# All 64 rows of each half in the score and attention products, and fewer products of ones

## The chip, the cores and the metric

The kernel runs on the 8 cores of one Trainium2 chip, two dies of four cores. Every core does the same work on its own four of the 32 batches, with the weights repeated. The metric is the device time of one execution, in microseconds, of the slowest core. A core has five engines that matter here: TensorE (PE, matrix products), VectorE (DVE), ScalarE (ACT), GpSimd (POOL) and SyncE (SP), which here issues all transfers (DMA).

## The reference

x is (32, 375, 128). Three blocks follow one another. This change touches the attention of the first.

```
qkv = x @ qkv_w + qkv_b                       # 8 heads of 16
scores = einsum('bhnd,bhmd->bhnm', q, k) / 4
M = max(scores, -1) - mean(scores, -1)
top = the 93 rows of the 375 with the largest M, for each batch and head
attn = softmax(scores in the chosen rows, -1e9 in all others)
out = attn @ v;  x = layernorm(x + out @ out_w + out_b)
x = layernorm(x + ffn(x))                     # 512 hidden, gelu
x = layernorm(elu(maxpool(conv3(x))))         # 375 -> 188 rows
h = x + distance_attention(layernorm(x))
h = h + mixture(layernorm(h))                 # 8 experts, 2 chosen for each token
```

A row that is not chosen has equal scores, so its result is the mean of the values.

## The kernel before

**Parts.** Queries and keys are wanted nearly exactly, while the products run in the type fp32r. So each is split into a rounded part and the rest, and the products with a selecting matrix (line 494, four for a pair of heads) put the parts of a pair of heads on the partitions of one "stack" `stacks[b // 2][:, b % 2, p, n]`: n is 0 for queries and 1 for keys, head 0 of the pair in rows 0 to 47 of the 128 and head 1 in rows 64 to 111 (K3 = 48, HALF = 64). Rows 48 and 112 (SHIFT = 48) hold the shift. ScalarE copies both stacks out of PSUM in one instruction of 752 columns (line 828) and adds a bias that is 1 in rows 48 and 112 and 0 elsewhere.

**Scores (s).** A unit is a pair of heads and 125 of the 375 rows, 12 for each batch. TensorE makes two products of 48 rows into two banks (line 510), VectorE takes both maxima (line 1065). Two sets of banks alternate, so unit n waits for the maxima of unit n - 2.

**Selection (c).** It is made twice, c0 for batches 0 and 1, c1 for 2 and 3. TensorE turns the maxima (522), VectorE copies them out (1073), and then come 12 rounds (r0 to r11) of an 8-largest search and a replacement (1078, 1082), each waiting for the one before. A mask follows, and TensorE turns it (534). Beside the rounds ScalarE negates the maxima (838), and SP stores them in DRAM (420) and loads them into rows 48 and 112 of the query stacks (425). The key stacks keep their ones there, so the product of both subtracts each row's largest score.

**Attention (f).** T products (562, two of 49 rows) give shifted scores turned, with keys on partitions. ScalarE takes the exponential (854). V products (575, eight instructions) multiply them with the values, four heads at a time. For batches 0 and 1 a T product has one set of banks and waits for the exponential before it. E copies the sums out (861).

**The rest.** Division (d: D0 and D1 divide the two halves of heads, U turns, O projects, N0 and N1 normalise), the feed-forward part, convolution and second attention (k), routing (g) and experts (m).

**Order.** Each engine runs a list of words in ORDERS, written out in full. A word such as s2 runs the next step of stage s for batch 2 on that engine. Many steps are empty on an engine: of k's first five steps on VectorE none does anything (apart from one small preparation at the start of k0). Engines wait for each other by semaphores only, and each does its own instructions strictly in the order of its list.

**Products of ones.** `keep_warm` multiplies a 128 x 128 block of ones with 376 columns of ones into a bank that is written over next. Its result isn't used. Four such products run ahead of the first turning (WARM = 4). WARM_ROUNDS names rounds of a selection with one, WARM_UNITS score units of a batch, WARM_T T products of a batch, each ahead of the step named:

```
WARM_UNITS = ((),(),(2,6,10),(2,6,10))
WARM_ROUNDS = ((1,3,5,7,9,11),())
WARM_T = ((0,4,8),(0,4,8),(),())
```

Of the kernel before, what the change touches and what calls it, by code (L numbers as in the profile page):

```python
# [7 lines left out]
ACT = mybir.ActivationFunctionType  # L8
# [8 lines left out]
BG = B // G  # L17
# [42 lines left out]
WARM_UNITS = ((),(),(2,6,10),(2,6,10))  # L60
WARM_ROUNDS = ((1,3,5,7,9,11),())
WARM_T = ((0,4,8),(0,4,8),(),())
# [48 lines left out]
    "DVE":  # L111
# [28 lines left out]
def shape_constants():  # L140

    k = np.zeros((128, 1), np.float32)
    k[[SHIFT, HALF + SHIFT]] = 1.0
    return k
# [14 lines left out]
def audio_tower(nc, a, out):  # L159
    with ExitStack() as ctx:  # L160
# [25 lines left out]
        one_col = sb("ones_of_shifts", [128, 1])  # L186
# [128 lines left out]
        s_one = sem("s_ones_of_shifts")  # L315
        s_xb = sem("s_output_bias_added")
# [61 lines left out]
        def _(sp):  # L378
# [4 lines left out]
            sp.dma_start(one_col[:], a["consts"]).then_inc(s_one, 16)  # L383
# [32 lines left out]
            def choose(g):  # L416
                first, end = CHOICES[g]
                of_heads = shift_dram[g].rearrange("(b p j) n -> j b p n", b=end - first, p=HP)
                sp.wait_ge(T["negated"], g + 1)
                sp.dma_start(shift_dram[g], neg[0:H * (end - first)].bitcast(F32)).then_inc(T["shifts_stored"], 16)  # L420
                sp.wait_ge(T["shifts_stored"], 16 * (g + 1))
                sp.wait_ge(A["stack"], HP * end)
                for j in range(2):
                    row = HALF * j + SHIFT
                    sp.dma_start(stacks[g][row:row + 1, :, :, 0, 0:N].bitcast(F32), of_heads[j:j + 1]).then_inc(T["shifts"], 16)
                yield
# [5 lines left out]
        def _(pe):  # L432
# [66 lines left out]
            def scores(b):  # L499
                for unit in range(UNITS):  # L500
                    n = UNITS * b + unit
                    if n >= 2:
                        pe.wait_ge(A["maxed"], n - 1)
                    p, t = divmod(unit, NT)
                    pe.wait_ge(A["stack"], HP * b + p + 1)
                    if unit in WARM_UNITS[b]:
                        keep_warm(score_banks(n))
                    for j in range(2):
                        rows = slice(HALF * j, HALF * j + K3)
                        last = mm(ps[0:TP, score_banks(n) + j, 0:NE], stack_of(b, p, 0)[rows, TP * t:TP * t + TP],  # L510
                                  stack_of(b, p, 1)[rows, :], start=True, stop=True)
                    last.then_inc(A["scores"], 1)
                    yield
# [24 lines left out]
            def attention(b):  # L538
# [8 lines left out]
                def T_(u):  # L547
                    j, k = divmod(u, 2)
                    q, t = divmod(j, NT)
                    if u == 0:  # L550
                        pe.wait_ge(T["shifts"], 32 * (CHOICE_OF[b] + 1))
                        if b == 0:
                            pe.wait_ge(A["stack"], HP * B)
# [6 lines left out]
                    for i in range(2):  # L560
                        rows = slice(HALF * i, HALF * i + SHIFT + 1)
# [218 lines left out]
        def _(act):  # L780
# [42 lines left out]
            def stack(b):  # L823
                if b == 0:
                    act.wait_ge(s_one, 16)
                for p in range(HP):
                    act.wait_ge(A["pair"], HP * b + p + 1)
                    fn(stacks[b // BG][:, b % BG, p], ps[:, STACK_BANKS[0]:STACK_BANKS[1] + 1, 0:NE], ACT.Identity,  # L828
                       bias=one_col[:]).then_inc(A["stack"], 1)
                    yield  # L830
# [512 lines left out]
```

## Time and profile before

| | us |
|---|---|
| median of 3 runs | 270.69 (269.79 to 270.99) |
| the profiled execution | 270.68 |
| its span on the slowest core, core 0 | 268.8 |
| spans of the eight cores | 266.2 to 268.8 |
| TensorE busy (share of the span) | 249.9 (93%) |
| VectorE busy | 170.5 (63%) |
| ScalarE busy | 162.9 (61%) |
| GpSimd busy | 31.1 (12%) |

The span runs from the first to the last instruction of a core; the time of an execution has a little more around it. Times in rows are microseconds from the start of the core's span unless marked ns. PE is TensorE's products, PEld its weight loads, which overlap them; SPq is SP's issuing of a transfer. A product in full fp32 is two instructions, and an engine can be "busy" in several pipelined instructions at once, which count once. The granted clock is given as a share of 2.4 GHz: 1.00 is the high level, 0.50 would be the low one of 1.2 GHz, and values between are stretches that hold some of each. "idle before" names the time for which an engine had nothing to do ahead of an instruction, and who ended it.

### The profile page before, as it was taken

To read this page: it belongs to the slowest core of one execution; us is meant where nothing else is said; L and a number is where in the kernel's file an instruction comes from. 1 tells how busy PE (TensorE), PEld (TensorE's weight loads), DVE (VectorE), ACT (ScalarE), POOL (GpSimd) and SP (SyncE) were. 2 spreads that over 40 slices of the span, in tenths; PEclk is the share of its full clock that TensorE was granted. 3 is DMA by queue.
4 is the path that set the end of the run, shared out by engine and by line. 5 is a ranking of instruction groups with operands and counts; after the bars stand their busy time and mean duration, and the time that the engine had idled before them with its cause. 6 is when DMAs were issued, how large, how long until landed. Compare 5 with 4: busy or idle time off the path is not lost.

```text
span 268.8 us, 4244 instructions; the slowest of 8 cores (266.2 to 268.8 us)
## 1 busy us (share of the span) xinstructions
PE 249.9 (93%) x1468; PEld 179.4 (67%) x1468; DVE 170.5 (63%) x516; ACT 162.9 (61%) x357; POOL 31.1 (12%) x57
## 2 busy tenths in 40 slices
PE   8799997989999688998999899999999999999991
PEld 4465765434444334434764697689899999999991
DVE  1278879998897997551687763658766554532331
ACT  2786675444456566596798468665665565556550
POOL 8140100001002001113022210202011001000000
PEclk9999999999999998899999999999999999999998
DMA  4459950000000000000000032000060005041000
GB/s 110 113 129 261 268 120 8 2 0 0 2 0 0 2 7 1 0 2 0 0 1 4 1 27 91 0 2 0 1 126 8 0 3 115 14 73 59 0 4 14
DMA packets 11037, 10.56 MB, mean 39 GB/s; under 512 B 3292, under 2 KB 7688, under 8 KB 11016
## 3 DMA queue, kind: packets, MB, share of 16 engines
q1 hardware_dynamic: 11016, 10.29, 15.8%
q8 instruction: 12, 0.20, 0.3%
q14 instruction: 9, 0.07, 0.1%
HBM read 9.83 MB, written 0.46 MB: 38 GB/s over the span
## 4 chain that ended last, share of the span: by engine, by line
PE 74%; DVE 14%; ACT 8%; issue 2%; POOL 0%; ACTq 0%; POOLq 0%
PE ps L751 15%; PE ps L737 15%; DVE choose_work L1082 5%; PE ps L510 5%; PE ps L439 4%; DVE top_v L1078 4%; PE ps L656 4%; PE ps L494 4%; ACT ex L854 3%; PE ps L575 3%; PE ps L635 3%; PE ps L562 3%; PE ps L639 3%; DVE maxes L1065 2%; PE ps L704 1%
## 5 line engine op out<-in xcount | busy, mean ns | idle before, releaser
L961 ACT ACTIVATE moe_hidden<-ps,mb 128x188 f32<-128x188 f32 x128 | 45.6, 413 | 27.4 <-PE ps L737 27.4
L737 PE MATMUL ps<-h2nT,mw 128*128 128x188 f32 x256 | 51.4, 324 | 0.0
L751 PE MATMUL ps<-moe_hidden,mw 128*128 128x188 f32 x256 | 51.0, 324 | 0.0
L1065 DVE TENSOR_REDUCE maxes<-ps 125x2 f32<-125x750 f32 x48 | 43.4, 934 | 11.8 <-PE ps L510 11.3
L854 ACT ACTIVATE ex<-ps 125x750 f32<-125x750 f32 x48 | 37.2, 799 | 20.9 <-PE ps L562 20.7
L737 PEld LDWEIGHTS ps<-h2nT,mw 128*128 128x128 f32 x256 | 42.2, 190 | 0.5
L751 PEld LDWEIGHTS ps<-moe_hidden,mw 128*128 128x128 f32 x256 | 41.9, 190 | 0.7 <-DVE moeT L1273 0.2
L1005 POOL TENSOR_TENSOR rstd<-veps,mhalf 94x2 f32<-94x2 f32 (+1 forms) x20 | 15.3, 769 | 134.7 <-DVE veps L1109 134.7
L1273 DVE SCALAR_TENSOR_TENSOR gated<-ps,mb,gate_bc 128x188 f32<-128x188 f32 x28 | 11.5, 411 | 19.7 <-PE ps L751 19.1
L439 PE MATMUL ps<-ones_f 128*128 128x376 f32 x44 | 21.1, 578 | 1.5 <-POOL ones_f L982 1.2
L575 PE MATMUL ps<-ex,v 125*32 125x375 f32 x192 | 19.8, 490 | 0.1
L891 ACT ACTIVATE hT<-ps,b 128x375 f32<-128x375 f32 x16 | 9.2, 573 | 12.6 <-PE ps L635 12.5
L635 PE MATMUL ps<-x1c,w 128*128 128x375 f32 x32 | 14.0, 518 | 2.9 <-ACT hT L891 2.8
L439 PEld LDWEIGHTS ps<-ones_f 128*128 128x128 f32 x44 | 8.2, 214 | 7.5 <-issue 4.2
L639 PE MATMUL ps<-hT,w 128*128 128x375 f32 x32 | 11.0, 484 | 1.3 <-ACT hT L891 1.3
L1078 DVE MAX8 top_v<-choose_work 16x8 f32<-16x375 f32 x22 | 11.8, 537 | 0.5
L1082 DVE MATCH_REPLACE8 choose_work<-top_v,choose_work 16x375 f32<-16x375 f32 x22 | 11.5, 521 | 0.0
L1277 DVE TENSOR_TENSOR moeT<-moeT,gated 128x188 f32<-128x188 f32 x28 | 9.9, 354 | 1.0
L562 PE MATMUL ps<-stacks_of_first_group 49*125 49x376 f32 x48 | 9.6, 397 | 0.8 <-ACT ex L854 0.5
L656 PE MATMUL ps<-hT,conv_w 128*128 128x375 f32 x24 | 10.1, 567 | 0.2 <-ACT hT L902 0.2
L828 ACT ACTIVATE stacks_of_first_group<-ps,ones_of_shifts 128x752 fp32r<-128x752 f32 x8 | 7.1, 885 | 5.0 <-PE ps L494 5.0
L510 PE MATMUL ps<-stacks_of_second_group 48*125 48x376 f32 x48 | 9.6, 403 | 0.5 <-DVE maxes L1065 0.5
(193 smaller groups left out, 376.4 us busy)
## 6 DMA issues: line engine op xcount, KB each, us to landing
mw<-in_W SPq DMA_DIRECT2D x1, 2048.0 KB, 11.0
gate_bc<-gate_scratch SPq DMA_DIRECT2D x4, 376.0 KB, 6.3
gate_bc<-gate_scratch SPq DMA_DIRECT2D x4, 282.0 KB, 5.8
x<-in_x SPq DMA_DIRECT2D x4, 187.5 KB
w<-in_ffn_w SPq DMA_DIRECT2D x2, 256.0 KB, 3.3
gate_bc<-gate_scratch SPq DMA_DIRECT2D x4, 94.0 KB, 4.7
out<-h SPq DMA_DIRECT2D x4, 94.0 KB
stacking_loaded<-in_stacking SPq DMA_DIRECT2D x1, 256.0 KB, 5.3
```

The lines of the kernel that those rows point to most:

```text
L439: mm(ps[:, bank, 0:NE], ones_f[:, 0:128], ones_f[:], start=True, stop=True)
L510: last = mm(ps[0:TP, score_banks(n) + j, 0:NE], stack_of(b, p, 0)[rows, TP * t:TP * t + TP], stack_of(b, p, 1)[rows, :], start=True, stop= ...
L575: last = mm(ps[32 * i:32 * i + 32, 4, 0:N], v4[b][0:TP, t, QH * q + i, :], ex[0:TP, j % EX, i, 0:N], start=(t == 0), stop=(t == NT - 1))
L635: mm(ps[:, banks[f % len(banks)], 0:N], w1[:, 128 * f:128 * f + 128], x1T[w], start=True, stop=True).then_inc(W[f"f{f}"], 1)
L656: last = mm(ps[:, X, 0:N], cw[:, k, :], x2p[w][:, k:k + N], start=(k == 1), stop=(k == 2))
L737: last = mm(ps[:, ring_bank(done), NB * k:NB * k + NB], mw1[:, e, 128 * f:128 * f + 128], h2nT[b][:], start=True, stop=True)
L751: last = mm(ps[:, output_bank(b, e), 0:NB], mw2[:, e, f, :], mh[e % 2][:, f, :], start=(f == 0), stop=(f == NF - 1))
L854: fn(ex[0:TP, j % EX, 2 * k:2 * k + 2, 0:N], ps[0:TP, turned_banks(b, u):turned_banks(b, u) + 2, 0:N], ACT.Exp, scale=1.0 / float(np.sqrt( ...
L961: fn(mh[e % 2][:, f, :], ps[:, ring_bank(2 * done + half), NB * k:NB * k + NB], ACT.Relu, bias=mb1[:, NF * e + f:NF * e + f + 1]).then_inc ...
L1065: vv.tensor_reduce(maxes[0:TP, t, b, 2 * p:2 * p + 2], ps[0:TP, bank:bank + 2, 0:N], AX.X, ALU.max).then_inc(A["maxed"], 1)
L1078: single(vv.max(top_v[rows], src[rows]))
L1082: single(vv.match_replace(dst[rows], top_v[rows], src[rows], -BIG))
```

## The change

- The score products and the T products use all 64 rows of each half. The ones in rows 48 and 112 would then enter the scores, so the stack's copy out of PSUM has no bias any more; all rows past 47 of a half are zero when the scores are made.
- The constant is now a row of 375 ones. ScalarE rounds it once (ahead of the first stack of batch 1), and in each selection SP waits until all maxima of the group are there and writes the row by two transfers (one for row 48, one for row 112) into the key stacks of the group. They stand ahead of the wait for the negated maxima. TensorE waits for 64 counts for each group instead of 32.
- WARM_UNITS and WARM_T are emptied: 12 products of ones go. WARM_ROUNDS and WARM are as before.
- The lists of POOL and DVE are written anew; those of SP, PE and ACT are as they were. Leaving out words whose step is empty, POOL's list is the same. DVE's differs by exchanges of neighbours: rounds 9 and 10 of c0 come before the maxima of score units 3 and 4 of batch 2; D0, D1 and N1 of batch 0 come after the maxima of units 2, 5 and 10 of batch 3; in c1, round 10 and k0's moments come before D0 of batch 1, and k0's elu part before N0 of batch 1; and some exchanges between k, g and m later on.

The two lists are cut in the diff to their first lines.

```diff
--- before.py
+++ after.py
@@ -57,9 +57,9 @@
 WARM_TURN = (0, 0, 0, 0)
 WARM_V = (0, 0, 0, 0)
 WARM_PAIR = ((), (), (), ())
-WARM_UNITS = ((),(),(2,6,10),(2,6,10))
+WARM_UNITS = ((),(),(),())
 WARM_ROUNDS = ((1,3,5,7,9,11),())
-WARM_T = ((0,4,8),(0,4,8),(),())
+WARM_T = ((),(),(),())
 
 P_ID, P_W, P_BQ, P_END = 0, 128, 128 + 3 * C, 129 + 3 * C
 
@@ -104,21 +104,21 @@
     "POOL":
-    "k0 k0 d0 d0 d0 d0 d0 d0 d1 k0 k0 k0 k0 k0 d1 k1 k1 k1 k0 k2 k1 k2 k1 k2 k2 d1 d1 k0 k0 d1 k1 k0 k3 k0 d1 k0 d2 "
+    "d0 k0 k0 k1 d0 d0 d0 k2 d0 k0 k1 k0 k0 d0 k0 k1 d1 k1 k3 d1 k1 k0 k0 k0 k0 k1 k0 k2 d1 d1 d1 k0 k2 k0 d1 k2 d2 "
...
     "DVE":
-    "s0 s0 s0 k1 s0 s0 s0 s0 s0 s0 s0 s0 s0 s1 s1 s1 s1 s1 s1 s1 s1 s1 s1 s1 s1 k0 k0 k0 s2 c0 c0 c0 c0 c0 c0 c0 c0 "
-    "c0 s2 k2 s2 c0 s2 c0 s2 k1 c0 s2 s2 s2 s2 c0 c0 s2 s2 s2 s3 m0 s3 d0 s3 c0 s3 s3 d0 d0 s3 d0 k1 s3 s3 k0 s3 k2 "
+    "s0 s0 s0 s0 s0 s0 s0 s0 s0 s0 s0 s0 s1 s1 s1 s1 s1 s1 s1 s1 s1 s1 s1 s1 k0 k0 s2 c0 k0 k1 c0 k2 c0 c0 k0 c0 c0 "
+    "m0 c0 c0 c0 s2 s2 k0 c0 c0 s2 c0 s2 s2 s2 s2 s2 c0 c0 s2 s2 s2 k1 s3 s3 k1 s3 d0 s3 s3 s3 d0 k3 s3 s3 d0 k2 m0 "
...
@@ -139,9 +139,7 @@
 
 def shape_constants():
 
-    k = np.zeros((128, 1), np.float32)
-    k[[SHIFT, HALF + SHIFT]] = 1.0
-    return k
+    return np.ones((1, N), np.float32)
 
 
 def stacking():
@@ -183,7 +181,8 @@
         moeT = sb("moeT", [128, NB])
         gated = sb("gated", [128, NB])
         gateT = [sb(f"gateT{b}", [E, NB]) for b in range(B)]
-        one_col = sb("ones_of_shifts", [128, 1])
+        one_row = sb("ones_of_shifts", [1, N])
+        one_rounded = sb("rounded_ones_of_shifts", [1, N], F32R)
         bv_col = sb("bv_col", [128, 1])
         bo_bc = sb("bo_bc", [128, C])
         wo = sb("wo", [128, C])
@@ -313,6 +312,7 @@
         s_lam_done = sem("s_lambda_scales")
         s_end = sem("s_zero_columns")
         s_one = sem("s_ones_of_shifts")
+        s_one_r = sem("s_rounded_ones")
         s_xb = sem("s_output_bias_added")
         A = {n: sem("A_" + n) for n in
              "x_turned xT xneg xcT q_proj k_proj v_proj q_hi k_hi v q_rem k_rem q_lo k_lo pair stack scores maxed".split()}
@@ -380,7 +380,7 @@
             sp.dma_start(early[:, 0:P_W], a["early"][:, 0:P_W]).then_inc(s_id, 16)
             sp.dma_start(early[:, P_W:], a["early"][:, P_W:]).then_inc(s_w0, 16)
             sp.dma_start(sel_f[:], a["stacking"]).then_inc(s_stk, 16)
-            sp.dma_start(one_col[:], a["consts"]).then_inc(s_one, 16)
+            sp.dma_start(one_row[:], a["consts"]).then_inc(s_one, 16)
             for b in range(1, B):
                 sp.dma_start(x[0:TP, b], xd[b]).then_inc(s_x[b], 16)
             for dst, src in const_loads:
@@ -416,10 +416,16 @@
             def choose(g):
                 first, end = CHOICES[g]
                 of_heads = shift_dram[g].rearrange("(b p j) n -> j b p n", b=end - first, p=HP)
+                sp.wait_ge(A["maxed"], UNITS * end)
+                if g == 0:
+                    sp.wait_ge(s_one_r, 1)
+                for j in range(2):
+                    row = HALF * j + SHIFT
+                    sp.dma_start(stacks[g][row:row + 1, :, :, 1, 0:N].rearrange("o b p n -> o (b p) n").bitcast(F32),
+                                 one_rounded[:, None, :].to_broadcast([1, BG * HP, N]).bitcast(F32)).then_inc(T["shifts"], 16)
                 sp.wait_ge(T["negated"], g + 1)
                 sp.dma_start(shift_dram[g], neg[0:H * (end - first)].bitcast(F32)).then_inc(T["shifts_stored"], 16)
                 sp.wait_ge(T["shifts_stored"], 16 * (g + 1))
-                sp.wait_ge(A["stack"], HP * end)
                 for j in range(2):
                     row = HALF * j + SHIFT
                     sp.dma_start(stacks[g][row:row + 1, :, :, 0, 0:N].bitcast(F32), of_heads[j:j + 1]).then_inc(T["shifts"], 16)
@@ -506,7 +512,7 @@
                     if unit in WARM_UNITS[b]:
                         keep_warm(score_banks(n))
                     for j in range(2):
-                        rows = slice(HALF * j, HALF * j + K3)
+                        rows = slice(HALF * j, HALF * j + HALF)
                         last = mm(ps[0:TP, score_banks(n) + j, 0:NE], stack_of(b, p, 0)[rows, TP * t:TP * t + TP],
                                   stack_of(b, p, 1)[rows, :], start=True, stop=True)
                     last.then_inc(A["scores"], 1)
@@ -548,7 +554,7 @@
                     j, k = divmod(u, 2)
                     q, t = divmod(j, NT)
                     if u == 0:
-                        pe.wait_ge(T["shifts"], 32 * (CHOICE_OF[b] + 1))
+                        pe.wait_ge(T["shifts"], 64 * (CHOICE_OF[b] + 1))
                         if b == 0:
                             pe.wait_ge(A["stack"], HP * B)
                     if u == 1 and b == BG:
@@ -558,7 +564,7 @@
                     if u in WARM_T[b]:
                         keep_warm(turned_banks(b, u))
                     for i in range(2):
-                        rows = slice(HALF * i, HALF * i + SHIFT + 1)
+                        rows = slice(HALF * i, HALF * i + HALF)
                         last = mm(ps[0:TP, turned_banks(b, u) + i, 0:NE], stack_of(b, 2 * q + k, 1)[rows, TP * t:TP * t + TP],
                                   stack_of(b, 2 * q + k, 0)[rows, :], start=True, stop=True)
                     last.then_inc(W["st"], 1)
@@ -821,12 +827,12 @@
                 yield
 
             def stack(b):
-                if b == 0:
+                if b == 1:
                     act.wait_ge(s_one, 16)
+                    fn(one_rounded[:], one_row[:], ACT.Copy).then_inc(s_one_r, 1)
                 for p in range(HP):
                     act.wait_ge(A["pair"], HP * b + p + 1)
-                    fn(stacks[b // BG][:, b % BG, p], ps[:, STACK_BANKS[0]:STACK_BANKS[1] + 1, 0:NE], ACT.Identity,
-                       bias=one_col[:]).then_inc(A["stack"], 1)
+                    fn(stacks[b // BG][:, b % BG, p], ps[:, STACK_BANKS[0]:STACK_BANKS[1] + 1, 0:NE], ACT.Copy).then_inc(A["stack"], 1)
                     yield
 
             def choose(g):
```

## Rows read from the trace of the kernel before

**Rows 1.** Cores: span and mean granted clock of each.
```profile
core 0: 268.8 us, clock 0.989
core 1: 267.6 us, clock 0.998
```
**Rows 2.** The page, part 4: shares of the chain that ended last.
```profile
PE 74%; DVE 14%; ACT 8%; issue 2%; POOL 0%; ACTq 0%; POOLq 0%
```
**Rows 3.** The chain in order of time, core 0: start, us, what.
```profile
58.71 0.95 DVE maxes L1065
...
63.57 0.83 PE ps L439 x2
...
98.17 0.53 DVE choose_work L1082
```
**Rows 4.** Stages of core 0: length, busy us (instructions) by engine, clock, DMA.
```profile
41.50:62.40 20.90, 18.06 (x84) 8.65 (x86) 19.97 (x44) 10.17 (x13) 0.00 (x0) 1.00 0.02 3
64.00:85.10 21.10, 20.20 (x131) 9.69 (x129) 18.00 (x34) 10.00 (x16) 2.52 (x3) 1.00 0.00 1
```
**Rows 5.** Timeline of TensorE, core 0: products of ones, value products.
```profile
48.73 0.79 PE L439 MATMUL ps<-ones_f 128*128 128x376 f32 x2
...
55.40 0.84 PE L575 MATMUL ps<-ex,v 125*32 125x375 f32 x8
...
60.06 0.84 PE L575 MATMUL ps<-ex,v 125*32 125x375 f32 x8
...
87.47 0.80 PE L439 MATMUL ps<-ones_f 128*128 128x376 f32 x2
```
**Rows 6.** Waits of VectorE, core 0, 64 to 85.1 us: total, times, longest.
```profile
DVE maxes L1065 <- PE ps L510: 2.4, 5, 0.9
DVE recip_sums L1130 <- PE ps L596: 0.2, 1, 0.2
```
**Rows 7.** Groups by line and shape, core 0: busy us, mean ns, idle before.
```profile
L510 PE MATMUL ps<-stacks_of_second_group 48*125 48x376 f32 x48 | 9.6, 403 | 0.5 <-DVE maxes L1065 0.5
...
L494 PE MATMUL ps<-q_part,stacking 128*128 128x376 f32 x16 | 5.2, 407 | 0.7 <-ACT k_part L814 0.7
```
**Rows 8.** Timeline of ScalarE, core 0, 8 to 10.5 us.
```profile
8.75 0.57 ACT L805 ACTIVATE q_part<-ps,early 128x376 fp32r<-128x376 f32 x1 [0.28 <-PE ps L462]
9.46 0.48 ACT L808 ACTIVATE k_part<-ps 128x376 fp32r<-128x376 f32 x1
```
**Rows 9.** Timeline of core 0, 42 to 51 us: transfers, first turned-score product.
```profile
42.58 0.35 SPq L420 DMA_DIRECT2D shift_scratch<-negated_rows  x1
...
44.11 1.41 SPq L425 DMA_DIRECT2D stacks_of_first_group<-shift_scratch  x2
...
50.77 0.43 PE L562 MATMUL ps<-stacks_of_first_group 49*125 49x376 f32 x2
```
**Rows 10.** Timeline of TensorE, core 0, 100 to 110 us.
```profile
100.27 1.80 PE L575 MATMUL ps<-ex,v 125*32 125x375 f32 x16
...
104.30 0.61 PE L562 MATMUL ps<-stacks_of_second_group 49*125 49x376 f32 x4
...
105.70 3.81 PE L656 MATMUL ps<-hT,conv_w 128*128 128x375 f32 x6 [0.20 <-ACT hT L902]
```
**Rows 11.** Stages of core 0 (first line) and core 3; clock third from end.
```profile
105.00:110.00 5.00, 4.80 (x15) 2.99 (x15) 1.01 (x4) 2.95 (x7) 0.00 (x0) 0.66 0.00 0
...
100.00:105.00 5.00, 4.80 (x26) 2.74 (x23) 3.64 (x15) 1.92 (x4) 0.85 (x1) 0.52 0.01 2
105.00:110.00 5.00, 5.00 (x29) 3.09 (x25) 1.79 (x7) 3.51 (x8) 0.00 (x0) 0.80 0.00 0
```
**Rows 12.** Timeline of TensorE, core 1, the same place.
```profile
105.85 2.13 PE L656 MATMUL ps<-hT,conv_w 128*128 128x375 f32 x6 [0.21 <-ACT hT L902]
```
**Rows 13.** Timeline of TensorE, core 3, the same place.
```profile
99.18 2.42 PE L575 MATMUL ps<-ex,v 125*32 125x375 f32 x16
...
104.34 0.99 PE L562 MATMUL ps<-stacks_of_second_group 49*125 49x376 f32 x4
```

20 rows, old and new, of the table ORDERS are left out of this document.

## The prediction

> **What bounds the kernel now.** I read the cores first. The slowest core takes 268.8 us, core 1, whose clock never falls before the last stage, 267.6 [rows 1]. The profiled execution is 270.68 us, so 1.88 us lie outside the span, and it stands at the median of the runs (270.69); sums are made on 270.68.
>
> The page gives TensorE 74% of the chain that ended last [rows 2]. That is an average over stages. In the chain, piece by piece, the last wait changes hands. From 41.6 to 59.7 us the chain is VectorE alone: rounds of the first selection with score maxima between them. From 59.7 to 85.6 it runs on TensorE, and products of ones are pieces of it. From 86.1 to 98.7 it is VectorE again (second selection), and behind the first convolution at 105.7 nearly all TensorE to the end [rows 3]. The stage table says how full each is: VectorE 19.97 of 20.90 us in the first, 18.00 of 21.10 in the second [rows 4].
>
> **The twelve products of ones.** Two instructions make one product. Twelve go, the first at 48.73 us, the last at 87.47; the four ahead of the first turning and six in the rounds stay. One is a piece of 0.83 us in the chain [rows 3, 5], so 12 x 0.83 = 10.0 us of TensorE.
> - Four (48.73 to 57.72) stand in the VectorE stage. VectorE was without gaps there, so 0; with that cover gone each would be worth 0.83.
> - Seven (the first at 63.57) stand in the stage whose chain TensorE holds: 7 x 0.83 = 5.8 us (an eighth, at 61.4, belongs to the rounds and stays). VectorE caps this. It waited for scores 2.4 us in 5 waits and 0.2 us for turned averages, in all 2.6 [rows 6]; its remaining work must be done before the last maxima are turned. I walked the order written for TensorE through the stage: the first maxima after 64 come without the 0.86 us wait; an exponential of 0.80 us and a turning of averages still hold back one score unit near 73 by 0.6 us; after that VectorE is full. By the walk the second division of the first batch finds its turned averages at 72.7 instead of 73.9, and the last maxima end at 83.0 instead of 85.0. So 2.6 - 0.6 = 2.0 us. Bounds: 1.2 (three places held back like that) and 2.6.
> - One (87.47) stands beside the second selection, VectorE's stage: 0.
> What gets free goes on whole: the second selection, the chain to the first convolution and then TensorE's own stage all start 2.0 us earlier.
>
> **64 rows instead of 48 and 49.** 192 products change. A product of 48 rows takes 403 ns, one of 128 rows and the same 376 columns 407 [rows 7]. 64 lie between: at most 192 x 0.001 = 0.2 us over all, on the path or not; I take 0, bounds -0.1 and +0.2.
>
> **The stack's copy without a bias.** No row shows it; the nearest are a copy of 376 columns at 0.48 us and one with a bias at 0.57 [rows 8]. Sixteen times 0.09 = 1.4 us of ScalarE. Bounds 0 and the whole 1.4; I take 0.1, nearer 0, because five of the sixteen copies stand in VectorE's stage and the chain before 41 us is TensorE's products.
>
> **Ones by DMA.** One more ScalarE copy, of a row of 375 columns (bounds 0 and the 0.48 us of the copy of 376 [rows 8]), falls into waits that ScalarE has for the pairs' products: 0. On SP two transfers per group now stand ahead of the negated rows' store. The two like them took 1.41 us to issue from 44.11; begun when the last maxima are there, at 41.57, they end at 43.0, and the store, before at 42.58, goes out 0.4 us later [rows 9]. Queued behind it: the two loads of shifts, and for them waits the first turned-score product at 50.77 (some 1.6 us earlier without two products of ones). Loads issued by 46.0 leave 3 us, and the store took 1.53 from its issue to the loads that waited for it: hidden, 0; if not, only ScalarE's exponentials start late. In the second group the ones leave long before the negation, so nothing is queued behind them. The wider wait on SP (all maxima) comes before the negation anyway.
>
> **VectorE's and GpSimd's orders.** Counting only words that do work, GpSimd's order is unchanged; VectorE exchanges neighbours of the same stage (a round before a score unit, a division after it). Same work, 0. The nearest danger is the second batch's first division, now behind one round and the moments: its turning by TensorE follows on the value products that end near 102.07 [rows 10], and both would be ready within 0.1 us of where they are today. Bounds -0.2 and +0.3 us.
>
> **The clock.** The granted clock is at the high level (2.4 GHz) from the start-up products on, except that core 0 shows 0.66 in 105 to 110 us and core 3 0.52 in 100 to 105, i.e. time at 1.2 GHz [rows 11]. What TensorE did before it by the order: pairs of 49 rows, turnings and averages with waits between, and value products now and then. There core 0 took 3.81 us for the convolution and core 1 at the high clock 2.13: a fall costs 1.7 us where TensorE sets the end [rows 10, 12]. Such a thin stretch arises anew where products of ones go: between the value products at 55.40 and 60.06 only pairs are left [rows 5], and again around 72 to 77. The fall comes at another time on core 3 than on core 0 and not before the end on core 1 [rows 11, 12], so its place is partly chance, and among eight cores I expect some to fall in the new stretches. In VectorE's stages part of the 1.7 us is covered: bounds 0 and 1.7, I take 0.6, nearer the covered end, because VectorE stays the bound. 64 rows instead of 48 put a third more rows to work in just these products; no row shows whether the clock heeds that.
> The Trainium skill (TensorE: Matmul & The Clock Gate, Part 1) has the low clock as the default, which activity releases, and its Part 4 says that transposes do not count as busy the same way. The trace agrees: core 0 fell behind a stretch in which the order has two sets of turnings, one on each side of the products at 104.30 [rows 10]. This rule speaks against the change, which takes activity away; taken alone it would give the last rival below, 274.6 us, where the sum by rows gives 269.2.
>
> **Sum.** 270.68 - 2.0 (products) - 0.1 (copy) + 0.6 (a new fall, partly covered) = 269.2 us. The late fall of before is left in it: some core still passes the thin stretch before the convolution.
>
> **Rivals.**
> - *No new fall, the late one stays*: 270.68 - 2.1 = 268.6. For it: more rows, and the stage gets denser as it gets shorter. 0.25.
> - *No fall at all*: the slowest core is then one like core 1, 1.2 us below core 0: 267.4. For it: if rows count, the late stretch profits too. Against it: that stretch has only about ten such pairs and much turning. 0.10.
> - *Forecast*: one new fall on the core that ends last, 269.2. 0.32.
> - *Two new falls, uncovered*: 270.68 - 2.1 + 2 x 1.0 = 270.6, no measurable change. 1.0 is what a value product (doubled from 0.77 us) and a pair of scores (+0.2) add ahead of VectorE's next unit. 0.15.
> - *The clock stays low for most of 60 to 85 us (slower).* Place: the second stage. At the low clock four 49-row products took 0.99 us instead of 0.61 and sixteen value instructions 2.42 instead of 1.80, though the first of these ran before the fall [rows 10, 13]. Some 24 pairs x 0.2 + 7 value products x 0.7 + 2 for turnings and projections = 12 us more; TensorE without its six products there has 21.1 - 20.2 + 5.0 = 6 us to spare [rows 4]; so +6 - 2.1 = 274.6. It decides from about 7 us at the low clock within the stage on; with half of it, 272.5. For it: core 3 stayed low for 6.8 us by its shares (0.52 over 5 us and 0.80 over 5 us: 4.8 + 2.0) [rows 11]. Against it: value products return every 2 to 6 us. 0.18.
>
> Within 0.5% (1.35 us, about what a measurement of this kernel tells from no change) lies 269.3 to 272.0. Faster: 0.25 + 0.10 less 0.03 for the lower bound of the gain, and half of the forecast, 0.16: 0.48. Same: the other half, 0.12 of the two falls and 0.03: 0.31. Slower: the last rival and 0.03 of the one before it: 0.21. Range 267.0 to 272.6: the two best cases with their bounds and the mild half of the slow one; it leaves out 0.2. The forecast's own range is 268.5 to 270.3.
>
> **What the profile after would show.** (1) Ten products of ones left, none behind 62 us. (2) 41 to 60 us unchanged in length, VectorE full. (3) The last maxima turned at 83.5 instead of 85.55 us, VectorE waiting under 1 us from 64 us on. (4) 64-row products at 400 ns, the stack's copy at 0.80. (5) Convolution starting at 103.7. (6) On some cores a share below 1.00 between 55 and 80 us, where the scores wait. I am wrong if the new thin stretches are at the low clock for long, if VectorE's waits there stay at 2 us or more, or if no core falls anywhere.

## Result, and the profile after

The change makes the kernel slower: 277.84 us (median of four executions: 277.24, 277.38, 278.29 and 287.21) against 270.24 us for the kernel before on the same chip, a ratio of 1.026 with a 95% interval of 1.023 to 1.030. Here and below, an execution in which the cores of one die run at a lower granted clock than those of the other, as in the one of 287.21 us, counts in the median and not in the ratio; where twelve products are gone and the old orders kept, the falls themselves often do this, and the ratios rest on two to four executions. The forecast was 269.2 us with a range up to 272.6. The profiled execution took 277.38 us, its slowest core 275.4.

First the cores of the kernel after (span, mean granted clock), against 0.989 and 0.998 of before [rows 1].
```profile
core 0: 273.9 us, clock 0.952
core 1: 267.6 us, clock 0.975
core 2: 270.2 us, clock 0.962
core 3: 275.4 us, clock 0.944
core 4: 273.8 us, clock 0.952
core 5: 269.0 us, clock 0.962
core 6: 267.3 us, clock 0.984
core 7: 274.9 us, clock 0.947
```
All eight cores run one program, yet their spans now differ by up to 8.1 us, and the span follows the clock: the four long cores are those at 0.952 and less.

Where that clock was lost, by stretches of 10 us of core 3 (columns as in [rows 4]; the clock is the third from the end):
```profile
50.00:60.00 10.00, 6.94 (x40) 2.60 (x40) 9.73 (x19) 3.98 (x5) 0.00 (x0) 1.00 0.01 2
60.00:70.00 10.00, 10.00 (x45) 5.19 (x45) 6.38 (x11) 3.50 (x6) 0.84 (x1) 0.50 0.00 0
70.00:80.00 10.00, 8.42 (x50) 3.54 (x42) 6.16 (x13) 3.45 (x6) 0.00 (x0) 0.65 0.01 2
80.00:90.00 10.00, 8.62 (x45) 4.64 (x45) 7.59 (x19) 4.52 (x7) 1.68 (x2) 0.66 0.00 0
```
A share s over a length L means 2 x (1 - s) x L at the low level of 1.2 GHz: 10.0, 7.0 and 6.8 us, together 23.8 us between 60 and 90. In 50 to 60 us TensorE is busy for 6.94 us, VectorE for 9.73; in the next row TensorE is at 10.00 and VectorE at 6.38. So TensorE sets the pace there, and not VectorE, which the prediction had as the bound. The second stage of core 0 in the kernel after, the same window as in [rows 4]:
```profile
64.00:85.10 21.10, 18.76 (x98) 10.18 (x94) 13.00 (x22) 7.70 (x13) 0.84 (x1) 0.58 0.00 1
```
VectorE did 18.00 us of work here before, now 13.00, so 5.0 us of its work has slipped out of the window. Its waits on core 3 between 60 and 92 us (total, times, longest) beside the 2.4 of [rows 6]:
```profile
DVE maxes L1071 <- PE ps L516: 9.0, 9, 1.8
DVE choose_rows L1079 <- PE ps L528: 0.8, 1, 0.8
```
The chain of core 3 (start, us, what), the part that answers to [rows 3]:
```profile
58.90 0.44 PE ps L516 x2
59.33 0.77 PE ps L581 x8
60.10 0.61 PE ps L568 x2
60.71 0.31 PE ps L516 x2
61.02 1.55 PE ps L445 x2
...
73.81 2.66 PE ps L581 x16
...
91.11 0.43 PE ps L528 x3
```
From 60.1 us on a pair of score or turned-score products takes up to 0.61 us where the one at 58.90 took 0.44. The product of ones that the change keeps takes 1.55 us instead of 0.83, sixteen value instructions 2.66 instead of the 1.80 of [rows 10]. The last maxima are turned at 91.1 us; the prediction had 83.5, from 85.55.

### The profile page after: what moved, and what is told of

It reads as the page before. It is cut to its first block, busy times and chain, and to the rows that moved or that the text cites. A ratio compares the mean times of both kernels' runs of the same rounds, so it can differ in the third digit from the quotient of the medians.

```text
span 275.4 us, 4200 instructions; the slowest of 8 cores (267.3 to 275.4 us)
## 1 busy us (share of the span) xinstructions
PE 250.1 (91%) x1444; PEld 180.3 (65%) x1444; DVE 169.5 (62%) x516; ACT 162.3 (59%) x358; POOL 31.0 (11%) x57
## 4 chain that ended last, share of the span: by engine, by line
PE 71%; DVE 17%; ACT 6%; DMA 2%; issue 2%; POOL 0%; ACTq 0%; DVEq 0%; POOLq 0%
PE ps L757 14%; PE ps L743 13%; PE ps L516 5%; DVE choose_work L1088 5%; DVE top_v L1084 4%; PE ps L581 4%; PE ps L662 4%; PE ps L500 3%; PE ps L568 3%; PE ps L641 3%; PE ps L645 3%; DVE maxes L1071 3%; PE ps L445 2%; ACT ex L860 2%; PE ps L602 1%
## 5 line engine op out<-in xcount | busy, mean ns | idle before, releaser
L1011 POOL TENSOR_TENSOR rstd<-veps,mhalf 94x2 f32<-94x2 f32 (+1 forms) x20 | 15.2, 759 | 139.7 <-DVE veps L1115 139.7
L581 PE MATMUL ps<-ex,v 125*32 125x375 f32 x192 | 22.9, 561 | 0.1
L516 PE MATMUL ps<-stacks_of_second_group 64*125 64x376 f32 x48 | 11.8, 504 | 2.8 <-DVE maxes L1071 2.8
L568 PE MATMUL ps<-stacks_of_first_group 64*125 64x376 f32 x48 | 11.7, 484 | 2.7 <-ACT ex L860 1.7
L516 PEld LDWEIGHTS ps<-stacks_of_second_group 64*125 64x125 f32 x48 | 6.0, 249 | 10.9 <-DVE maxes L1071 8.3
L568 PEld LDWEIGHTS ps<-stacks_of_first_group 64*125 64x125 f32 x48 | 5.5, 226 | 10.3 <-ACT ex L860 8.5
L445 PE MATMUL ps<-ones_f 128*128 128x376 f32 x20 | 10.8, 659 | 1.2 <-POOL ones_f L988 1.2
```

The source lines that it names most:

```text
L568: last = mm(ps[0:TP, turned_banks(b, u) + i, 0:NE], stack_of(b, 2 * q + k, 1)[rows, TP * t:TP * t + TP], stack_of(b, 2 * q + k, 0)[rows, : ...
L581: last = mm(ps[32 * i:32 * i + 32, 4, 0:N], v4[b][0:TP, t, QH * q + i, :], ex[0:TP, j % EX, i, 0:N], start=(t == 0), stop=(t == NT - 1))
```

## The experiments

Every time below is a median; "before" is the kernel before, run between them on the same chip (270.58 to 270.76 us). One theory (A) was that the missing products let the clock fall and that this is all; another (B) that something else in the change (rows, ones by DMA, the copy, the orders) costs time at the high clock too; a third (C) that the rows matter to the clock.

**All twelve products back in the kernel after.**
```diff
-WARM_UNITS = ((),(),(),())
+WARM_UNITS = ((),(),(2,6,10),(2,6,10))
-WARM_T = ((),(),(),())
+WARM_T = ((0,4,8),(0,4,8),(),())
```


> The changed kernel with its twelve products of ones put back where they were (64 rows, ones by transfer, copy without bias and new orders stay). Theory 1 (the loss is the low clock between 55 and 92 us, brought by the removal alone): no fall between 55 and 90 us, 270.2 us, within 0.7 of the kernel before. Theory 2 (64 rows, the transfers or the new orders slow the kernel themselves): 274 us or more, with VectorE's waits where the rows differ.

Measured: 271.98 us, ratio 1.0055 (1.0036 to 1.0074). So 5.9 us hang on the products (277.84 less 271.98), and no core is below 1.00 between 55 and 90 us. But it isn't the kernel before: 1.4 us remain against the 270.58 us of before, at a high clock (seven cores at 0.993 to 0.999 with 267.1 to 268.4 us). Theory A explains the most, B the rest.

**The kernel before with nothing but the twelve products removed.** The same two lines, emptied in the kernel before.

> The kernel before with nothing changed but the twelve products of ones taken out: 48 and 49 rows, ones by the bias, old orders. Theory 1, rows do nothing for the clock: the same falls as in the changed kernel, 277.8 us plus or minus 1.5. Theory 3, more rows hold the clock up in part: more and longer falls here than in the changed kernel, 280 us or more. Theory 2 (the loss is not from the removal): 268 to 272 us.

Measured: 281.64 us (five of six between 280.96 and 282.44), ratio 1.042 (1.039 to 1.046). The removal alone is 3.8 us worse than the whole change. Cores 0 and 4 by the shares of the granted clock, 60 to 80 and 80 to 100 us:
```profile
60.00:80.00 20.00, 19.27 (x88) 8.48 (x89) 12.27 (x21) 6.74 (x10) 0.84 (x1) 0.50 0.00 0
...
80.00:100.00 20.00, 18.22 (x72) 7.75 (x70) 14.80 (x35) 10.24 (x14) 1.68 (x2) 0.50 0.00 0
```
The first row is core 0, low for the whole 20 us; the second is core 4, low for the whole of the next 20. Something else in the change makes the low stretches shorter.

**Only the first four of the twelve back in the kernel after.** These stand in VectorE's stage, where the prediction gave them a worth of nothing.
```diff
-WARM_UNITS = ((),(),(),())
+WARM_UNITS = ((),(),(2,6),())
-WARM_T = ((),(),(),())
+WARM_T = ((0,4),(),(),())
```


> The changed kernel with only the first four of the twelve products back (score units 2 and 6 of batch 2, turned products 0 and 4 of batch 0), which stand in the first selection's stage, where VectorE is the bound. Theory 1: the fall near 60 us goes, those near 77 to 81 and 91 us stay; 272 to 275 us. If the falls near 60 us cost nothing because VectorE covers them: no change from 277.8. If one fall brings the next and the second stage holds by itself: 268.6 us.

Measured: 271.60 us, ratio 1.0037 (1.0022 to 1.0053). Four pairs of instructions that nobody waited for give back 6.2 us. No core is low near 60 us any more; every core has two low stretches later instead, one behind 70 us and one behind 90. Cores 0 and 1, 60 to 80 us:
```profile
60.00:80.00 20.00, 17.14 (x118) 8.73 (x118) 17.36 (x36) 9.86 (x15) 1.70 (x3) 0.91 0.00 1
60.00:80.00 20.00, 17.20 (x120) 9.10 (x120) 17.26 (x30) 9.82 (x15) 0.84 (x1) 0.87 0.00 1
```
0.91 and 0.87 are 3.6 and 5.2 us at the low clock, and VectorE still does 17.3 us of work in the window. Core 0 turns the last maxima at 83.75 us, about where the prediction put it (83.5), so a fall of 3.6 us is covered there. Core 1, low for 7.0 us until 90, turns them at 85.88: some 2 us are not. Beyond 90 us both are low for 6.6 to 6.8 us more, and from that turning to the convolution core 0 takes 21.93 us, where core 1 of before took 20.15. So the prediction's 0.6 us fits one short fall in the second stage, and nothing longer.

**Two products more in the kernel before,** ahead of turned scores in the stage that leads up to the convolution, where the late fall of before lies [rows 11].
```diff
-WARM_T = ((0,4,8),(0,4,8),(),())
+WARM_T = ((0,4,8),(0,4,8,10),(0,),())
```


> The kernel before with two products of ones more, ahead of turned product 10 of batch 1 (near 98 us) and 0 of batch 2 (near 102 us), where TensorE waits for VectorE and ScalarE. Theory 1 (a fall before the convolution costs the slowest core 1.7 us, and a product in a wait costs nothing): no fall between 96 and 110 us on any core, 269.0 us, 1.2 below the kernel before. Rival (the products delay the turning they stand before): 270.2 to 271.8 us.

Measured: 269.89 us, ratio 0.9980 (0.9965 to 0.9994), all cores at 0.994 to 0.998, and none below the high clock before 260 us. It is a small gain by adding work, 0.7 us and not the 1.2 expected: on cores that don't fall, the second batch's last normalization starts 25.76 us after the second selection's copy of the rows, and in before 25.38, so 0.4 us of the products' own time shows.

**Rows, ones by DMA and the copy, with the old orders and all twelve products.** This is the kernel of the first experiment with the orders of VectorE and GpSimd as before.

> This is the kernel before with 64 rows, the ones by DMA and the copy without a bias; its twelve products and its old orders of VectorE and GpSimd stay. With the new orders the same kernel took 271.98 us, 1.4 us above the kernel before. Theory A (the new orders cost it, since they put a division's steps and two rounds one place later): 270.3 to 270.8, no difference from before, and no score unit or turning starts over 0.5 us later than before. Theory B (rows, ones by DMA or the copy cost it): 271.7 to 272.2, as with the new orders. Theory C (by the prediction's sum, rows and copy a gain of 0.1 and orders at nothing): 270.3 in both kernels, which the run with the new orders already contradicts.

Measured: 269.62 us, ratio 0.9968 (0.9954 to 0.9983); one of the eight executions took 1231.8 us, with spans of 474.8 to 1229.8 us at a clock of 1.00, for which no cause was found, and is left out of the ratio. With the new orders it was 271.98: the orders cost 2.36 us, though they hold the same work. Against before, rows, ones by DMA and copy give 1.0 us. Cores that don't fall are as long as those of before (265.5 to 267.5 us at 0.995 to 0.999, against 265.7 to 267.9); what is gone, in four of the other seven executions, is any core at 0.980 to 0.989 before the last stage, and with it the core of 268.7 to 268.9 us that sets the end in thirteen of fourteen executions of before. The gain is the late fall of before, not the copy.

**The kernel after with the old orders.** No product of the twelve is in it.

> This is the kernel after with the old orders of VectorE and GpSimd; no product of ones of the twelve is in it. Two readings follow. Against the kernel after (277.8 us): if the new orders cost 1.4 us and the low clock does not cover it, 276.4; if the end is set by TensorE at the low clock, they are worth nothing here, 277.8. Against the removal alone with 48 and 49 rows (281.6 us, cores at the low clock for 27 to 51 us in all): if the 64 rows hold the clock up in part (theory: rows are heeded), low stretches of 17 to 27 us in all on the slow cores and 276 to 278; if rows are not heeded and the new orders made the difference, 281 to 282 and low stretches of 40 us or more.

Measured: 274.17 us, ratio 1.0136 (1.0103 to 1.0169). Without the products the old orders are worth 3.7 us, and this is 7.5 us below the removal with 48 and 49 rows. It is also some 2 us less than either reading had expected. Two of its cores:
```profile
core 0: 270.9 us, clock 0.956
...
core 3: 264.5 us, clock 0.992
```
Core 3 shows what the change was worth where the clock held: it is low for 3.4 us around 60 us and then not before 260. Its second stage, and its waits between 61 and 92 us (of the 1.5 us, 0.6 lie in the window of [rows 6]):
```profile
64.00:85.10 21.10, 17.78 (x134) 8.85 (x132) 19.16 (x38) 12.43 (x19) 2.52 (x3) 1.00 0.01 2
```
```profile
DVE maxes L1071 <- PE ps L516: 1.5, 3, 0.9
DVE choose_rows L1079 <- PE ps L528: 0.6, 1, 0.6
DVE recip_sums L1136 <- PE ps L602: 0.2, 1, 0.2
```
And the last maxima turned, core 3 and then core 0 of the same execution:
```profile
82.98 0.49 PE L528 MATMUL ps<-early,maxes 125*16 125x125 f32 x3 [0.39 <-DVE maxes L1071]
```
```profile
89.26 0.49 PE L528 MATMUL ps<-early,maxes 125*16 125x125 f32 x3 [0.19 <-DVE maxes L1071]
```
Cores differ by up to 1.5 us at this place: in before they turn at 84.23 to 85.70 us (mean 85.0), here the four cores that were low for at most 3.4 us by then at 82.82 to 83.64 (mean 83.1). The 2.0 us of the sum were there, measured as 1.9. Core 0 of the same program passes the place 6.3 us after core 3.

**The same, with the rows at 48 and 49 again.** Ones by DMA, the copy without a bias and the old orders stay.
```diff
-rows = slice(HALF * j, HALF * j + HALF)
+rows = slice(HALF * j, HALF * j + K3)
...
-rows = slice(HALF * i, HALF * i + HALF)
+rows = slice(HALF * i, HALF * i + SHIFT + 1)
```


> The same kernel with 64 rows (after with old orders) took 274.17 us, and the removal alone 281.6. This one has the rows back at 48 and 49, and keeps the ones by DMA, the copy without a bias and the old orders; none of the twelve products is in it. If it is the rows that hold the clock up: 280 to 283, with cores at the low clock for 27 us or more from 60 us on. If the ones by DMA or the copy made the difference: 274 to 275, and low stretches as with 64 rows (17 us at most).

Measured: 280.61 us (278.06 to 281.69), 6.4 us above the same kernel with 64 rows. This bears out theory C: 16 rows more (15 in the turned-score products) at the same duration hold the clock up in part. Two cores of it, 80 to 100 us, against core 3 of the kernel with 64 rows (third line):
```profile
80.00:100.00 20.00, 17.30 (x76) 7.66 (x73) 15.23 (x37) 10.43 (x14) 1.68 (x2) 0.64 0.00 1
80.00:100.00 20.00, 17.88 (x56) 7.66 (x53) 15.41 (x37) 10.48 (x15) 1.18 (x2) 0.50 0.01 1
```
```profile
80.00:100.00 20.00, 15.19 (x87) 6.43 (x79) 18.50 (x51) 12.31 (x19) 1.48 (x2) 1.00 0.02 4
```
TensorE is busy for 17.3 and 17.9 us of 20 with the clock at 0.64 and 0.50, for 15.2 at 1.00. A TensorE that is busy nearly all the time is here a sign of the low clock and no protection from it.

**VectorE's new order, GpSimd's old,** in the first experiment's kernel (all products, 64 rows).

> With all products and 64 rows the new orders of both engines took 271.98 us, the old of both 269.62. This one has the new order of VectorE and the old of GpSimd. If VectorE's order costs it (a pair of maxima behind rounds, the first batch's two divisions and its normalization one pair of maxima late, so that turnings wait): 271.8 to 272.1. If GpSimd's order does: 269.5 to 269.8. In between: shared.

Measured: 271.94 us, ratio 1.0034 (1.0014 to 1.0053), as with both new orders. GpSimd's order is worth nothing, VectorE's all of it.

**VectorE's new order up to its last maxima of the first selection's stage, the old one from there on.** GpSimd's order is old.

> With all products and 64 rows VectorE's new order took 271.94 us, its old 269.62. It differs from the old in two places: in the first selection (41 to 60 us) rounds and pairs of maxima change places, and from 64 us on the divisions and the normalization of the first batches stand one pair of maxima or one round later. This kernel has the first exchange alone. If the divisions standing late cost the 2.3 us (turnings and projections of TensorE wait for them): 269.5 to 269.9. If the first exchange does (TensorE's score units wait for banks and run out of work): 271.7 to 272.1. Shared: between.

Measured: 270.90 us (269.84 to 271.5), ratio 1.0007 (0.9990 to 1.0023): between the ends, by the medians 1.3 us from the first exchange and 1.0 from the rest. Three places on core 4 of each: the start of the first and of the second selection's copy of the rows, and of the second batch's last normalization step. First with the late products and the old order:
```profile
41.33 0.53 DVE L1079 COPY choose_rows<-ps 16x375 f32<-16x375 f32 x1
...
85.89 0.54 DVE L1079 COPY choose_rows<-ps 16x375 f32<-16x375 f32 x1 [1.05 <-PE ps L528]
...
111.64 0.86 DVE L1120 TENSOR_SCALAR xn<-xn,mv,rstd 125x128 f32<-125x128 f32 x3
```
then with the first exchange:
```profile
40.35 0.53 DVE L1079 COPY choose_rows<-ps 16x375 f32<-16x375 f32 x1
...
85.25 0.54 DVE L1079 COPY choose_rows<-ps 16x375 f32<-16x375 f32 x1 [1.05 <-PE ps L528]
...
111.00 0.86 DVE L1120 TENSOR_SCALAR xn<-xn,mv,rstd 125x128 f32<-125x128 f32 x3
```
and with both engines' new orders:
```profile
40.26 0.53 DVE L1079 COPY choose_rows<-ps 16x375 f32<-16x375 f32 x1
...
85.86 0.54 DVE L1079 COPY choose_rows<-ps 16x375 f32<-16x375 f32 x1 [0.74 <-PE ps L528]
...
112.50 0.86 DVE L1120 TENSOR_SCALAR xn<-xn,mv,rstd 125x128 f32<-125x128 f32 x3 [0.97 <-POOL rstd L1011]
```
From copy to copy it is 44.56, 44.90 and 45.60 us; from the first copy to the normalization 70.31, 70.65 and 72.24. But of the 1.6 us that the last pair shows, 0.9 come behind the second copy, where the second batch's first division stands behind a round and the moments, and they are made up soon: from the first copy to the next normalization, at 120 us, it is 79.00, 79.31 and 80.06. So at the high clock the first exchange costs 0.3 us and the rest 0.75, nearly all of it in the second stage. There TensorE waits 0.8 us for the first batch's division and 0.4 for its normalization (core 4, 61 to 86 us), and with the old order for neither; VectorE then waits 3.7 us for scores instead of 2.4.

That is 1.1 of the 2.36 us. The rest is the late fall, which comes more often: with 64 rows and the old orders a core at 0.980 to 0.989 shows in three of seven executions, with the first exchange a core at 0.985 to 0.991 in eight of twelve (270.6 to 271.5 us; the other four 269.8 to 270.5), with VectorE's whole new order one at 0.986 to 0.988 in eleven of fifteen, both kernels that have it taken together. Why it comes more often wasn't tested.

**Late products, rows and old orders together.** The diff is that of the two products more, on the kernel with rows and old orders.

> This is the kernel before with 64 rows, ones by DMA and the copy without a bias, old orders, all twelve products, and two products more, ahead of turned scores in the stage up to the convolution. Two more with 48 and 49 rows gave 269.89 us, 0.7 less than before, and no core fell. If rows and copy are worth nothing: 269.9. If they give 0.1 to 0.3 where TensorE sets the end: 269.6 to 269.8. If rows, ones by DMA or the copy are what cost 1.4 us: 271.2. No core falls before the end in any of these.

Measured: 269.84 us, ratio 0.9971 (0.9960 to 0.9982), the same as with 48 rows. With the clock held by products, rows, ones by DMA and copy add nothing: from the first selection's copy to the second's it is 44.56 us here and 44.58 with 48 rows.

**Three products fewer.** From that kernel, out of the stage that TensorE held:
```diff
-WARM_UNITS = ((),(),(2,6,10),(2,6,10))
+WARM_UNITS = ((),(),(2,6),(2,6))
-WARM_T = ((0,4,8),(0,4,8,10),(0,),())
+WARM_T = ((0,4,8),(4,8,10),(0,),())
```


> This is the kernel with the two late products, 64 rows and old orders, less three products of the stage from 60 to 85 us (the last of each of the two sets ahead of scores, the first of the second set ahead of turned scores), so that each thin stretch keeps one. If the clock holds with these, VectorE's waits there shrink by up to 1 us: 268.9 to 269.6, and no core falls. If thinning by three is enough for a fall: one low stretch of 3.4 or 6.8 us on most cores between 60 and 90 us, and 270.5 to 272, as with the first four products alone (271.6).

Measured: 268.45 us, ratio 0.9918 (0.9905 to 0.9930). 1.4 us for three products, and no core falls before 260 us.

**Two fewer still.**
```diff
-WARM_UNITS = ((),(),(2,6),(2,6))
+WARM_UNITS = ((),(),(2,6),(6,))
-WARM_T = ((0,4,8),(4,8,10),(0,),())
+WARM_T = ((0,4,8),(4,8,10),(),())
```


> The kernel with three fewer and two late products took 268.45 us; four of its products were pieces of the chain of 0.83 us each between 60 and 105 us. This one leaves out two of these four (the one between two sets of value products at 68 us, and the one at 101 us ahead of the last attention's second part). If the clock holds: 0.5 to 1.7 us less, 266.8 to 267.9, no core below the high clock before 260 us. If the places left thin let it fall: low stretches of 3.4 to 6.8 us near 72 or 105 us on some cores and 269 to 271.

Measured: 268.10 us, ratio 0.9903 (0.9881 to 0.9925); all cores at 0.993 to 0.999, none low before 260 us. By its median it is the fastest version here, though its interval overlaps with the one above. It lies 2.6 us below before and 9.7 below after, with nine products besides the six of the rounds, where before has twelve. The two were pieces of the chain of 0.83 us each and gave 0.35 together, less than the 0.5 to 1.7 expected. No core fell, so it isn't the clock that took the rest back; which wait did was not followed up.

## Why the prediction was wrong

The step that failed is the clock's term, "+0.6 (a new fall, partly covered)", and in it the ground "nearer the covered end, because VectorE stays the bound". It measured about 6 us: with the old orders the kernel took 274.17 us, 5.6 above the 268.6 that the other terms give (270.68 - 2.0 - 0.1), and cores that hardly fell show those other terms to be right.

- *Place.* Right. The thin stretch between 55.40 and 60.06 us [rows 5] was named, and seven cores fell at 58 to 61 us, one near 54.
- *Number and length.* Wrong. I took the falls that before shows, 3.4 us on core 0 and 6.8 on core 3 [rows 11], as the length of any fall, though there the dense convolution follows at once. In the second stage score pairs, turnings and waits follow, and on cores 0, 3, 4 and 7 the low clock lasted 17 to 21 us (shares of 0.54 to 0.58 between 60 and 80), and a second stretch of 6.8 us followed beyond 80. That value products return every 2 to 6 us was written against this case; they were there and did not end it.
- *Price.* At the low clock TensorE is the bound: VectorE waited 9.0 us on core 3. Cores of one execution give the price without the change's other parts: core 0 against core 3 with the old orders, 6.4 us for clock shares of 0.956 and 0.992, i.e. 2 x 0.036 x 268 = 19 us at the low clock, 0.33 us per microsecond. Cores 3 and 6 of the kernel after give 8.1 us for 0.944 and 0.984, i.e. 22 us, 0.37 per microsecond. The last rival had this mechanism with +6 us, for 20 us low, and a chance of 0.18. Its size was right; 274.6 lay 3.2 us below what came. (Half of its +6 us gives 270.68 + 3 - 2.1 = 271.6; for the 272.5 that the prediction has there, and on which the range's upper end rests, it shows no working.)
- *Those 3.2 us* are the orders; with the old ones the kernel took 274.17 us. "Same work, 0", bounds -0.2 to +0.3, was the second step that failed: 2.36 us with the products, 3.7 without. At the high clock the order costs 1.1 us; the rest came with more time at the low clock, the slowest core at 0.939 to 0.947 with the new orders and at 0.946 to 0.960 with the old, one execution of each left aside. I had looked at whether work was added, not at what TensorE waits for: the first batch's division and normalization stand ahead of a turning and of what follows it, and TensorE waited 0.8 and 0.4 us for them. The danger that I did name, the second batch's division, came late by 2.4 us against the second copy, not within 0.1, and yet was made up by 120 us.
- *Four products "so 0; with that cover gone each would be worth 0.83".* As time on the path they were worth nothing, and were the most important of the twelve: put back, they returned 6.2 us. The prediction asked what each product costs and not, product by product, what it holds up.
- *Products in the second stage, -2.0.* Right where the clock held: last maxima turned at 82.98 us on core 3 with the old orders (83.5 forecast), 1.9 us earlier on average than in before; from 64 us on VectorE waited 0.6 us for scores instead of 2.4, as the sum had it.
- *64 rows, 0.* Right as a duration: in the two groups that lie outside the falls 411 and 406 ns on core 6, against 414 and 409 for the same groups of before. As a hold for the clock it was left open ("no row shows whether the clock heeds that"); it is worth 6.4 us without the products; with them rows, ones by DMA and copy together are worth 1.0 us, where before has its late fall, and nothing where no core falls.
- *Copy without a bias, -0.1.* Its duration, 0.80 us instead of 0.89, came as written; its share in the time can't be told from nothing.
- *Ones by DMA, 0.* Right, and with more cover than I had: the ones were issued before the negation, and nothing is queued behind them. SP on core 3 (start, us), beside [rows 9]:
```profile
38.99 1.46 SPq L424 DMA_DIRECT2D stacks_of_first_group<-rounded_ones_of_shifts  x2
41.78 0.37 SPq L427 DMA_DIRECT2D shift_scratch<-negated_rows  x1
```
- *The list of signs.* (1), (2) and (4) came as written, (6) on all cores. (3) and (5) came on no core: the earliest turned the last maxima at 84.96 us, the convolution starts at 105.31 us on core 6 and at 111.22 on core 3, and even core 6 waited 3.0 us for scores from 64 us on. With the old orders core 3 had both, the second at 103.12 us. Two of the three signs of being wrong that the prediction named, long low stretches and waits of 2 us or more, were there.

The rule of the Trainium skill (TensorE: Matmul & The Clock Gate, Part 1), that the low clock is the default and activity releases it, spoke for the last rival. The runs agree with it: with 48 and 49 rows and the old orders it is 281.64 us without any of the twelve products, 270.58 with all of them and 269.89 with two more.

What stays open: why four cores are back at the high clock by 65.3 us and the others not before 76.7. They differ from the start, where the first eight instructions of ones take 4.67 to 5.38 us, but not in a way that sorts the four from the others, and nothing was run on that. Nor was it tried which of the first four products are needed, or whether it is their work or their place that holds the clock. Nor was the ones' DMA run apart from the copy; together they are worth at most the 1.0 us between 281.64 and 280.61, which overlap.

## What to carry to other kernels

Ask of every filler instruction what it holds up besides what it costs: one that no engine waits for can be worth more than one on the chain (6.2 us for four against 1.4 for three). If a change thins out TensorE, price the whole stage at the low clock, from rows at that level, and see whether the bound changes hands; here it did, and the low clock cost about 6 us where 0.6 was forecast. An order that holds the same work isn't the same order: look at who waits for what is moved. And when cores of one program differ, read the price of a fall from the cores that had it against those that hadn't.
